# One 512-token tile of a shared network moved behind the routed tiles, with the next layer's opening placed between its matmuls

## What was changed

The shared network of the last 512 tokens (tile 7) no longer runs with the other seven, but as a last tile of its own behind the half tile. The order is seven shared tiles, eight routed tiles, the half tile, the late tile. The late tile's weights are the shared network's, loaded and split a second time in the manner of a routed tile. Tile 7 is still normalised and scored for the gate at its old place (within the shared tile with index 5), since the routing needs all scores, and it is loaded and normalised again for the late tile; the routed tiles take its rows straight from `x1`, copied to `x1s`, and the late tile adds its result to `x2`. The first tile of `a1` is then complete while the late tile still runs, and nearly all of `a1`'s opening (keys, first transposes, queries, scores, softmax, second norm) is placed between the late tile's pieces; its weights, the context and the first tile have places in SBUF of their own. Only the values, the transposes of the second tile and the split of one weight stay behind the last piece.

```diff
-    OPENING = KEYS_4 + VALUES_2 + XT_0_4 + QT_4 + XT_4 if final else XT_0_4 + KEYS_4 + QT_4 + XT_4 + VALUES_2
+    OPENING = (KEYS_4 + XT_0_4 + QT_4 + VALUES_2[:1] + XT_4 + VALUES_2[1:] if final else
+               XT_0_4 + KEYS_4 + QT_4 + XT_4 + VALUES_2)
...
+    PLACED_BESIDE = {(4, 1): ((KEY, 0),), (5, 0): ((KEY, 1),), (5, 1): ((KEY, 2),), (6, 0): ((KEY, 3),),
+                     (7, 1): ((XT_0, 0), (XT_0, 1)), (8, 0): ((XT_0, 2), (XT_0, 3)), (8, 1): ((QT, 0),),
+                     (9, 0): ((QT, 1),), (9, 1): ((QT, 2),), (10, 0): ((QT, 3),)}
+    BESIDE = defaultdict(tuple)
+    for (j, _), uses in PLACED_BESIDE.items():
+        BESIDE[j + 1] += uses
+    BEHIND = VALUES_2[:1] + XT_4 + VALUES_2[1:]
...
+    def early_sync(sp, j, piece_done, before):
+
+        if j == 11:
+            load_context(sp)
+            load_biases(sp)
+        if j == 13:
+            sp.wait_ge(piece_done, before + 1)
+            load_keys_weight(sp)
+
...
+            sp.wait_ge(mlp.turn_full, mlp.turned_x)
+            load_first_x(sp)
+            sp.wait_ge(k_ready, KC)
+            load_weight(sp, wq_raw, wq, w_in[0])
             sp.wait_ge(mlp.w_ready, mlp.ALL_CHUNKS)
-            load_weight(wq_raw, wq, w_in[0])
-            load_weight(wo_raw, wo, w_in[1])
...
+            mlp.late_store(sp)
+            for n in range(2):
+                sp.dma_start(res[:, n], xv[n]).then_inc(res_loaded[n], 16)
+            sp.wait_ge(cleared, 2)
...
+        def beside(j, piece_done, before):
+
+            if j == 5:
+                norm_terms(0)
+            if j == 7:
+                pool.wait_ge(piece_done, before + 5)
+                clear_keys(pool)
+            if j == 10:
+                norm_terms(1)
+            if j == 11:
+                pool.wait_ge(piece_done, before + 10)
+                clear_values(pool)
+            if j >= 13:
+                normalise(0, 0, j - 13)
...
+        def beside(j):
+
+            if j == 2:
+                context_hi(act)
+            if j == 4:
+                for h in range(2):
+                    keys_hi(act, h)
+            if j == 5:
+                act.wait_ge(small_in, 48)
+            for use in BESIDE.get(j, ()):
+                open_hi(*use)
+            if j in (6, 7):
+                norm(0, 0, range(2 * j - 12, 2 * j - 10))
+            if j == 7:
+                weights_hi(0, wq_hl)
+            if j >= 12:
+                exponent(0, 0, j - 12)
+            if j in (12, 13):
+                norm(1, 1, range(2 * j - 24, 2 * j - 22))
+            if j == 14:
+                for h in range(2):
+                    values_hi(act, h)
...
+        def beside(j):
+
+            if j == 2:
+                context_lo(dve)
+            if j == 4:
+                for k in range(KC):
+                    keys_lo(dve, k)
+            if j == 5:
+                dve.wait_ge(small_in, 48)
+            for use in BESIDE.get(j, ()):
+                open_lo(*use)
+            if j in (5, 10):
+                norm_stats(j // 10, j // 10, 1)
+            if j == 7:
+                weights_lo(0, wq_hl)
+            if 11 <= j < 11 + SUB:
+                softmax_shift(0, 0, 0, j - 11)
+            if j >= 12:
+                softmax_sum(0, 0, j - 12)
+            if j >= 14:
+                for k in range(2 * j - 28, 2 * j - 26):
+                    values_lo(dve, k)
+
...
+        def beside(j, part):
+
+            uses = PLACED_BESIDE.get((j, part), ())
+            if uses[:1] == ((KEY, 0),):
+                pe.wait_ge(c_ready, 1)
+                pe.wait_ge(k_ready, KC)
+            if uses[:1] == ((XT_0, 0),):
+                pe.wait_ge(normed_x, SUB)
+            if uses[:1] == ((QT, 0),):
+                pe.wait_ge(w_ready, 1)
+            for use in uses:
+                open_use(*use)
+            if part == 1 and 10 <= j < 10 + SUB:
+                if j == 10:
+                    pe.wait_ge(free, QUERY_DONE)
+                scores(0, 0, j - 10, False)
+
         def opening():
             if final:
-                pe.wait_ge(c_ready, 1)
-                pe.wait_ge(k_ready, KC)
-                for g in range(KC):
-                    pe.wait_ge(mlp.out_ready, mlp.ALL_OUT - 3 + g)
-                    key(g, range(KC)).then_inc(full, 1)
+                pe.wait_ge(score_free, SUB)
                 pe.wait_ge(v_ready, KC)
-                for use in VALUES_2:
-                    open_use(*use)
-                pe.wait_ge(normed_x, SUB)
-                for use in XT_0_4:
-                    open_use(*use)
-                pe.wait_ge(w_ready, 1)
...
-        body(0, False)
-        with eng.Fori(1, NT - 1) as s:
-            body(s, False)
-        body(NT - 1, False)
-        body(NT, True)
-        with eng.Fori(NT + 1, LAST - 1) as s:
-            body(s, True)
-        body(LAST - 1, True)
-        body(LAST, True)
+        body(0, FIRST)
+        with eng.Fori(1, NS - 2) as s:
+            body(s, FIRST)
+        body(NS - 2, FIRST)
+        body(NS - 1, FIRST)
+        body(NS, ROUTED)
+        with eng.Fori(NS + 1, HALF_TILE - 1) as s:
+            body(s, ROUTED)
+        body(HALF_TILE - 1, ROUTED)
...
+    NS = NT - 1
+    HALF_TILE = NS + NT
+    LATE = HALF_TILE + 1
...
+    LATE_SLOT = [0, 1, 2, 9, 7, 3, 4, 5, 6, 8, *range(10, CH)]
...
+            if kind is LATER:
+                for j in range(CH):
+                    sp.wait_ge(w_ready, chunk(s, j - RING, True))
+                    sp.dma_start(stage[:, j % RING, 0:WCOL], w_all[0][j]).then_inc(routed_in[j % RING], 16)
+                    a1.early_sync(sp, j, piece_done, CH * LATE)
+                sp.wait_ge(scattered_out, ALL_SCATTERED)
+                sp.dma_start(res[:], x2v[NS]).then_inc(res_loaded, 16)
+                return
...
+                    else:
+                        sp.wait_ge(turn_full, KC * s)
+                        sp.dma_start(x, xv[NS]).then_inc(x_loaded, 16)
...
+                if to_streamed and j + FAR_AHEAD >= CH:
                     split(s + 1, j + FAR_AHEAD - CH, True)
...
+                act.wait_ge(piece_done, CH * (s - 1) + (LATE_SLOT[j] if is_at(s, LATE) else j) + 1)
...
+                if with_extra and j == 2:
+                    norm_stats(EXTRA, NS, False, NS - 1)
+                if with_extra and j == 3:
+                    norm_shift(EXTRA)
+                if more and j == (11 if is_at(s, NS - 1) else 10 if with_extra else 8):
+                    norm_stats(next_norm(s, kind), s + 1, to_routed, loads)
+                if more and j == (12 if is_at(s, NS - 1) else 11 if with_extra else 10):
+                    norm_shift(next_norm(s, kind))
                 if not (is_at(s, 0) and j < EARLY):
                     hidden_lo(dve, s, j, n)
-                if not more:
...
                 if j + 1 < CH and not (is_at(s, 0) and j + 1 < EARLY):
-                    up(s, j + 1, routed)
+                    up(s, j + 1, streamed)
+                if kind is LATER:
+                    a1.early_tensor(pe, j, 0)
...
```

More of the change, by code:

```diff
@@ L318, in store_values, with load_weight @@
                          v_all[:, b].bitcast(F32).rearrange("p h n -> p (h n)")).then_inc(kv_stored, 16)
-    def sync(sp, mlp):
[L321 to L340, removed]
+    def load_weight(sp, raw, w, done):
+        sp.dma_start(raw[:], w.rearrange("(k p) n -> p k n", p=P)).then_inc(done, 16)
@@ L342, in sync, with load_first_x @@
+    def load_first_x(sp):
+        for i in range(SUB):
+            sp.dma_start(x[:, 0, i], xv[0][:, i]).then_inc(x_first[i], 16)
+    def early_sync(sp, j, piece_done, before):
[5 more added lines that the diff above has]
+            load_keys_weight(sp)
+    def sync(sp, mlp):
         if final:
-            sp.wait_ge(mlp.piece_done, mlp.ALL_PIECES - CH + 3)
-            load_keys_weight()
@@ L358, in sync @@
+            sp.wait_ge(v_ready, KC)
             for r in range(3):
                 sp.dma_start(rows[:, r, :], row_dram[r:r + 1, :].to_broadcast([P, D])).then_inc(rows_in, 16)
-            for i in range(SUB):
-                sp.wait_ge(x_first[i], 16)
-            sp.dma_start(x[:, 1], xv[1]).then_inc(x_loaded[1], 16)
-        else:
[L364 to L368, removed]
+            mlp.late_store(sp)
@@ L429, in attention, with clear_keys, clear_values, early_gpsimd @@
     ALL_STORED = 16 * (NT - 1 + SUB)
-    def clear_pairs(pool):
+    def clear_keys(pool):
         pool.memset(kbd[:].bitcast(F32), 0.0).then_inc(cleared, 1)
+    def clear_values(pool):
         pool.memset(vbd[:].bitcast(F32), 0.0).then_inc(cleared, 1)
[L435 to L438, removed]
+    def early_gpsimd(pool, j, piece_done, before):
+        gpsimd(pool, early=(j, piece_done, before))
+    def gpsimd(pool, mlp=None, early=None):
         def normalise(v, par, i):
@@ L488, in last_norm_affine @@
             pool.wait_ge(f_scaled, done + 1)
+        def beside(j, piece_done, before):
[11 more added lines that the diff above has]
```

(161 more changed lines are left out.)

406 lines of the change are left out of this document (223 added, 183 removed).

## What the kernel has to compute

```python
x = x + tanh(g_xattn[0]) * L0_xattn(layernorm(x), ctx)   # causal cross-attention, 16 heads of 32
x = x + tanh(g_ffn[0])   * L0_ffn(layernorm(x))
x = x + tanh(g_xattn[1]) * L1_xattn(layernorm(x), ctx)   # cross-attention with biases
x = x + tanh(g_ffn[1])   * L1_ffn(layernorm(x))          # ends in a layer norm with gain and bias

def L0_ffn(x):                  # 512 -> 2048 -> 512, three networks
    top1 = argmax(softmax(x @ gate_w.T))                 # one of 2 experts for each token
    routed = relu(x_masked @ w1[e] + b1[e]) @ w2[e] + b2[e], summed over e
    shared = relu(x @ sw1 + sb1) @ sw2 + sb2             # for every token
    return routed + shared
```

## The kernel as it stood

| what | before |
|---|---|
| time, median of 3 runs | 2189.78 us (2188.56 to 2195.79) |
| the profiled execution: time, span of its profile | 2193.96 us, 2191.8 us |
| TensorE busy | 2139.8 us, 98% |
| VectorE, ScalarE, GpSimd busy | 1013.8, 902.5, 892.9 us (46%, 41%, 41%) |
| first and last start of the half tile's matmuls | 1776.77 us, about 1826.3 us |
| distance of the half tile's pieces (VectorE's splits of the hidden values, 1795.00 and 1797.82 us) | 2.82 us |
| distance of full matmuls of 512 columns (1764.06, 1764.29 us) | 0.23 us |
| loads of 1024 KB of x into `x_tiles`, issue to landing, median of 22 | 6.5 us |
| loads of 512.5 KB of weights into `ml_stage`, median of 160 | 3.6 us |

### Its profile

How to read it: one execution, slowest core, us unless ns; L and a number is a source line. 1 busy time by engine, 2 the same in 40 slices (tenths; PEclk the granted TensorE clock), 3 DMA queues, 4 the chain that set the end, 5 groups by cost and what they waited for, 6 DMA issues and landing times. The chain is left out here.

```text
span 2191.8 us, 28957 instructions
## 1 busy us (share of the span) xinstructions
PE 2139.8 (98%) x10334; PEld 1790.7 (82%) x10334; DVE 1013.8 (46%) x1694; ACT 902.5 (41%) x1346; POOL 892.9 (41%) x776
## 2 busy tenths in 40 slices
PE   8999999999999999999999999999999998999995
PEld 7888888888888888887888888888888886788884
DVE  7888885423333233232222222322222125989887
ACT  5444544422223222223444444444444454455452
POOL 2322143300000000016466565575665761368785
PEclk9999999999999999999999999999999998999998
DMA  7132234112021020224344343453443446021312
GB/s 249 44 97 92 74 137 147 65 58 77 0 77 60 17 77 0 77 59 86 121 144 151 105 149 113 139 158 106 148 139 100 155 148 232 25 63 63 125 44 77
DMA packets 113219, 219.00 MB, mean 100 GB/s; under 512 B 36584, under 2 KB 37625, under 8 KB 112892
## 3 DMA queue, kind: packets, MB, share of 16 engines
q1 hardware_dynamic: 103964, 191.30, 27.7%
q0 software_dynamic: 9184, 26.76, 3.5%
HBM read 177.10 MB, written 39.88 MB: 99 GB/s over the span
## 5 line engine op out<-in xcount | busy, mean ns | idle before, releaser
L1287 DVE TENSOR_TENSOR ml_h<-pair,ml_h 128x512 fp32r<-128x512 f32 (+1 forms) x272 | 183.7, 675 | 968.2 <-ACT pair L1436 968.1
L1436 ACT ACTIVATE ml_h<-pair,ml_b 128x512 fp32r<-128x512 f32 (+1 forms) x272 | 184.2, 677 | 862.8 <-PE pair L119 862.8
L117 PE MATMUL bank<-ml_w,ml_h 128*128 128x512 f32 x1056 | 416.2, 394 | 5.7 <-DVE ml_h L1287 5.7
L117 PE MATMUL pair<-xt,ml_w 128*128 128x512 f32 (+1 forms) x1088 | 416.6, 383 | 0.0
L119 PE MATMUL pair<-xt,ml_w 128*128 128x512 f32 (+1 forms) x1088 | 416.5, 383 | 0.0
L118 PE MATMUL pair<-xt,ml_w 128*128 128x512 f32 (+1 forms) x1088 | 416.5, 383 | 0.0
L118 PE MATMUL bank<-ml_w,ml_h 128*128 128x512 f32 x1056 | 412.7, 391 | 0.0
L119 PE MATMUL bank<-ml_w,ml_h 128*128 128x512 f32 x1056 | 412.5, 391 | 0.0
L1279 POOL TENSOR_TENSOR ml_w<-ml_stage,ml_w 128x1024 fp32r<-128x1024 f32 x160 | 384.2, 2401 | 0.0
L118 PEld LDWEIGHTS pair<-xt,ml_w 128*128 128x128 f32 x1088 | 204.6, 188 | 40.5
L117 PEld LDWEIGHTS pair<-xt,ml_w 128*128 128x128 f32 x1088 | 204.6, 188 | 40.6
(11 more groups left out here) (191 smaller groups left out, 3320.6 us busy)
## 6 DMA issues: line engine op xcount, KB each, us to landing
ml_stage<-w_all SPq DMA_DIRECT2D x160, 512.5 KB, 3.6
x_tiles<-x SPq DMA_DIRECT2D x22, 1024.0 KB, 6.5
a_res<-x SPq DMA_DIRECT2D x16, 1024.0 KB, 8.0
ml_other<-w_all SPq DMA_DIRECT2D x32, 256.5 KB, 5.9
ml_res<-x SPq DMA_DIRECT2D x8, 1024.0 KB, 5.6
x1s<-ml_res SPq DMA_DIRECT2D x8, 1024.0 KB, 4.3
x<-a_res SPq DMA_DIRECT2D x7, 1024.0 KB, 4.4
out<-a_res SPq DMA_DIRECT2D x7, 1024.0 KB, 4.5
```

What stands on the lines that cost most here:

```text
L117: pe.matmul(out, w[0], x[1], start=start, stop=False)
L1287: dve.tensor_tensor(h_hl[:, j % 2, 1, 0:n], hid_bank[j % 2][:, 0:n], h_hl[:, j % 2, 0, 0:n].bitcast(F32), ALU.subtract).then_inc(hid_ready, 1)
L1436: last = act.activation(dst, hid_bank[j % 2][:, 0:n], ACT.Relu, bias=b1[:, j:j + 1])
```

## A guess before measuring

TensorE was taken to bound the kernel through the network and to wait where the change acts. 21 us less 4, 6 and 1 gave a gain of 10 us: 2179 us, range 2166 to 2192 us.

## On the chip

Run time stayed within half a per cent, up by 0.24%.

The changed kernel takes 2196.95 us (median of 19 runs, 2195.38 to 2199.54); the kernel before took 2192.48 us (median of 19 runs, 2187.9 to 2195.79). The ratio is 1.0024, with a 95% interval of 1.0017 to 1.0032: slower by a quarter of a per cent, where 0.5% faster was forecast.

The account below looks back on a forecast made before the run.

Parts of the forecast that it names:

- charge for the half tile: Half tile: TensorE stands because VectorE splits piece 8 some 7 us late; 6 us, plus 1 us for the reciprocal root.
- gain of the opening: End of half tile into second attention: keys, queries and scores get a tile around them, so waiting goes; 17 us.
- one added wait, in the half tile: VectorE's late-tile statistics ahead of piece 8 need x, issued only behind the scatter; x arrives near 1806 us; charged 6 us.
- GpSimd's late root: Half tile: GpSimd's eight further splits of 2.4 us each delay the reciprocal root a little; may cost 1 us.
- 21 us of waits and slow clock: Half tile's end to second attention's first probabilities: about 15.6 us of TensorE waits plus some 5.5 us of stretched matmuls.
- 4 us of waits behind the late tile: Values and second tile's transposes stay behind the last piece, with VectorE's residuals, splits and row scaling in their way.
- 5.5 us of stretched matmuls: Behind the waits after the half tile, the lower granted clock stretches matmuls, costing some 5.5 us more.
- two stretches that the prediction names: Behind the waits from the half tile's end: two stretches of 10 us at granted clock 0.83 and 0.62.
- one of its waits, 2.6 us: Among TensorE's longest three waits, 6.3, 2.9 and 2.6 us, placed from the half tile's end to the first probabilities.
- Products were indeed only moved: Whole kernel: no product is removed; late tile's matmuls stood among the shared tiles before, and the opening's are the same.
- The rival of the prediction: Late tile: VectorE or ScalarE makes hidden values late, 1.5 us for each of 14 pieces, 2201 us; slower by over 0.3%: 0.11.

## Looking back

### Why the prediction was wrong

The forecast was 2179 us, some 10 us below the kernel before; the changed kernel took 2196.95 us, 4.5 us above it. Of the 14 us between the two, 8.0 us lie in the shared tile with index 5 (tile 5), which was not priced at all, 3.4 us a charge for the half tile that was too small, and 2.8 us a gain of the opening that was put too high.

**The step that failed: tile 5 was given no price.** The prediction counted one added wait, in the half tile, and passed over the second place where the change puts a norm: tile 7's extra norm and scoring within tile 5. There VectorE takes the statistics ahead of its split of piece 2, while the load of x is issued only after a wait for the store of the tile before and five other loads. VectorE stood 9.7 us, TensorE 4.4 us, and then the granted clock was 0.70 for 5.6 us. The tile grew from 88.8 to 96.8 us, 6.3 of the 8.0 us by this wait and the slow clock. This is the main cause of the outcome: with that load alone issued first, the tile took 90.5 us and the kernel 2189.69 us instead of 2196.95 us, and its ratio to the kernel before went from 1.0024 to 0.9988. The same reasoning as for the half tile (where in the queue is the load issued, at which piece is it used) would have shown it; it was made for one of two places.

**The half tile's charge was too small.** The mechanism held: x came 27.7 us after the half tile's first piece (1723.4 less 1695.7 us), where the prediction had it come 27.6 us after (1806 less 1778.4 us), late for piece 8, and TensorE waited 6.9 us. By the prediction's own times (x near 1806 us, statistics of 3 us) the split comes at 1809 us, where the kernel before made it at 1800.8 us; that is 8 us late, not the 7 it states, and 6 were charged for TensorE. With 1 us for a late reciprocal root the charge was 7 us, and 10.4 us measured. Missing were the slow clock behind the wait (0.52 for 5.3 us, which is 2.5 us) and smaller waits of 1.1 us. The Trainium skill, "TensorE: Matmul & The Clock Gate", "What's actually happening", says that the array's clock is gated down when TensorE has been idle; the trace agrees, with 0.52 after an idle stretch of 6.9 us. In these two tiles the slow clock added 0.3 to 0.4 of the wait: 4.4 us of waiting made 6.3 us in tile 5, and 8.0 us made 10.4 us in the half tile.

**GpSimd's late root was called a microsecond; it was a second wait under the first.** With only the load of x moved ahead, TensorE waited 5.1 us for the root, and the half tile became 0.2 us shorter. With root and load both moved it became 6.7 us shorter and the kernel took 2189.33 us. Some 3.7 us stayed, with ScalarE waiting 3.4 us for weights and taking 2.9 us for four normalisations in a row.

**The opening's gain was put a little too high.** The prediction took about 21 us of waits and slow clock around the end of the half tile, left 4 us of waits behind the late tile, and so expected 17 us. The traces give 14.2 us. Of waits 4.2 us were indeed left there, but the slow clock behind them was put at nothing: 0.67 for 4.3 us and 0.83 for 11.7 us, together 3.0 us. The 5.5 us of stretched matmuls do not come out of the two stretches that the prediction names (7.93 us busy at 0.83 and 4.19 us at 0.62 make 2.9 us); two more, 10.0 us busy at 0.86 and 7.13 us at 0.83, make up the rest. And one of its waits, 2.6 us, does not lie behind the half tile but in it, at its last piece but one. There, in the kernel before, ScalarE stood in front of the split of the context, whose load came late, and the hidden values stood behind it:

```profile
1819.80 1.06 ACT L531 ACTIVATE a_c_hl<-a_c_raw 128x1024 fp32r<-128x1024 f32 x1 [5.09 <-DMA a_c_raw<-ctx_t]
1820.76 0.46 ACT L1436 ACTIVATE ml_h<-pair,ml_b 128x256 fp32r<-128x256 f32 x1
```

So the trace of before already showed the mechanism that the prediction missed in tile 5: a side job that waits for its load, ahead of the network's split on an engine that works in order. Products were indeed only moved: the eight routed tiles take 710.8 us in both kernels, and the late tile with the opening inside has one wait of 2.0 us. With the opening taken out from between the late tile's pieces and run behind them, the kernel took 2236.05 us, 39 us more.

**The rival of the prediction did not come true.** It had VectorE or ScalarE make the late tile's hidden values late piece after piece. That rival's time, 2201 us, came near the measured one by accident: the loss lay in two other tiles.

The sum closes. The opening gains 14.2 us, tile 5 costs 8.0 us, the half tile 10.4 us, the last shared tile gains 0.3 us: 3.9 us slower from tile 5 on in the traces, against 4.5 us in the medians. With both places mended the kernel took 2181.9 us, ratio 0.9952 (0.9936 to 0.9968), 10.5 us below the kernel before by the ratio. That this is the size of the forecast is partly luck: the two mended tiles account for 13.0 us of the 15.1 us gained on the changed kernel, and 13.0 less 3.9 is 9.1 us; and the forecast had charged 7 us for a half tile that is mended here.

Open is how much of the 3.7 us left in the half tile belongs to the weights' late issue and how much to the four normalisations; neither was tried by itself.

### What to carry to other kernels

When work is moved to a new place, list every place that it leaves or enters, and for each one read from the DMA issues when its input is issued and from the engine's timeline at which piece it is used: an engine that runs its program in order and waits for a load holds up everything behind it, the critical split too. A wait that is taken away may uncover another nearly as long (6.9 us for the load, 5.1 us for the root under it), so look for the next releaser before giving a gain. Add the slow clock behind a wait to its price, from rows of the same kernel: here 0.3 to 0.4 of the wait itself. And when a median moves by 2 us, look in the trace whether the edited tile did: here another tile varied by 3 us from trace to trace.

### What the runs showed that was not expected

- Short waits were enough for the lower clock. From 440 to 788 us TensorE was busy without a gap at 1.00; behind the wait of 4.4 us it ran at 0.50 for some 3 us (0.70 over 5.6 us), behind the wait of 6.9 us at 0.50 for some 4 us (0.52 over 5.3 us). In the kernel before, a wait of 2.6 us was followed by 4.4 us at 0.62, and in the changed kernel one of 2.0 us by 4.3 us at 0.67. With both tiles mended, waits of 1.3 and 1.8 us in the half tile left the clock at 1.00.
- The Trainium skill, "PSUM — Partial Sum Buffer", "Engine vs sequencer instructions", says that the queues of VectorE, ScalarE and GpSimd are strictly first in, first out. The traces agree: VectorE left the split of piece 2 undone for 9.7 us behind statistics whose input was missing, though the hidden values had been ready since about 797.8 us.
- The same opening costs very different amounts by its order: behind the late tile it had 36 us of waits of TensorE, in the kernel before 13 us.
